# A four-layer graph network on one core: adjacency loaded by casting DMAs, two passes moved to ScalarE, and separate instruction lists for the ends

## The chip, the cores and the metric

One NeuronCore of a Trainium2 chip runs the whole program. The metric is the device time of one execution in microseconds (us); lower is better. A kernel's time is the median of its runs. Engines are named as in the profile: PE (TensorE, matmuls), PEld (its weight loads), DVE (VectorE), ACT (ScalarE), POOL (GpSimd), SP (SyncE, which here only issues DMAs).

## What is computed

There are 16 independent graphs of 512 nodes with 128 features and an integer adjacency matrix of 512 x 512 per graph. Every graph passes four layers, each wrapped in a residual and a layer norm:

```
x = ln(x + transformer(x, adj))        # 8 heads; edge allowed if adj or adj^T > 0, or self; FFN of 512
x = ln(x + gat(x, adj))                # softmax over leaky_relu(el[i] + er[j], 0.2) where adj > 0
x = ln(x + relational(x, adj))         # sum over r = 1..4 of (adj == r) @ x @ W[r], plus a bias
x = ln(x + conv2(x, adj))              # twice: elu(x @ root + b + ((adj == 1)^T @ x / degree) @ near)
```

## The kernel before, in words

Nodes lie on the 128 partitions in four tiles; a graph's features are one [128, 4 x 128] tile, an adjacency matrix one [128, 4 x 512] tile. The work on a graph is cut into some 120 named steps in three roles. Role "attn" is the attention: per head and row tile one S step (scores, L509), whose maximum DVE takes (L884); two M steps, which turn 16 maxima each, negate them on ACT and send them by a small DMA into a row of q_pack (L458); 32 T steps (L525 and L527, the shifted scores with the edge mask added by an identity matmul), whose exponential ACT takes (L730); 8 V steps (L542). Role "mid" is the rest of the transformer and the GAT. Role "late" is the relational layer and the two convolutions. Role "next" prepares the next graph: projections, adjacency, the bounce of q and k through DRAM into q_pack and k_pack.

**Order.** Each engine has one list written out by hand (PE_ORDER, ACT_ORDER, DVE_ORDER, POOL_ORDER, SP_ORDER, L99 to L144). `program` (L93) repeats it for every iteration i; a step works on graph i - lag, so while attention runs on graph i, mid runs on graph i - 1 and late on graph i - 2. In the first and last iterations the same list is used, with the steps left out whose graph does not exist. Engines run their lists strictly in order and wait on semaphores. S, T and M share a ring of three PSUM banks in PE's order; a bank is free again when DVE (S) or ACT (T, M) has read it.

**Adjacency.** SP loads adj as int32 into the one buffer adj_in (L426), DVE clamps and casts it to bf16 codes (L839, "codes.0"). Then SP loads the transposed matrix into the same buffer (L429, after waiting for codes.0) and DVE casts it too ("codes.1"). SP spills both bf16 matrices to DRAM (L430, L433) and reads them back two iterations later for the late role (L438, L442). "barred" (L852, L856, L862) makes the attention mask of both, "no_edge" (L846) the GAT's mask, "rel_mask" (L984) and "is_one" (L988) the late masks.

**Packing.** "bounce" (L446) writes q and k in two parts to DRAM; "pack" (L454) reads them back into q_pack and k_pack, eight DMAs of 128 KB for heads 0 to 3 (pack.0, needed by S.0) and eight for heads 4 to 7 (pack.1, needed by S.16). On SP, pack.0 stands behind M.1, x, adjT and the first spill; pack.1 follows it and waits until all T steps of the graph before are done; then come adj and the store of the output (L463).

**GAT.** DVE takes row maxima of the masked scores (L936) into big_b, adds el (L945), takes max(0.2 x, x) (L957), and makes the shift of the softmax from the maxima (L943, L949, L953). ACT takes the exponential with row sums (L760). **ELU.** DVE takes min(pre, 0) (L1021), ACT the exponential (L800), DVE max(exp - 1, pre) (L1024). **Layer norms.** DVE: bn_stats (L897), bn_aggr (L902); POOL: add of eps (L1087), power -0.5 (L1092); DVE: the scaling (L907). POOL also makes residual operands, x_bo and x_b2 among them (L1098, L1099), between rstd.2 and rstd.3 of role mid.

Of the kernel before, what the change touches and what calls it, by code (L numbers as in the profile page):

```python
# [112 lines left out]
""")
ACT_ORDER = order("""
    attn.T.22@1 attn.T.23@1 attn.T.24@1 attn.T.25@1 attn.T.26@1 attn.T.27@1 attn.T.28@1 attn.C.0@1 attn.T.29@1
    attn.T.30@1 attn.T.31@1 mid.high.0@2 mid.C.1 late.agg.0 mid.back.0 next.proj.0 late.agg.1 late.agg.2 late.agg.3
    next.proj.1 mid.z.0 mid.ff1.0 mid.ff1.1 mid.ff1.2 mid.ff1.3 attn.M.0 late.degree.0 late.high.0 attn.T.0 late.y3.0
    attn.T.1 late.near.0 attn.T.2 attn.T.3 attn.T.4 attn.T.5 attn.T.6 attn.T.7 late.elu.0 late.part.0 mid.y1.0
    late.part.1 attn.T.8 attn.T.9 mid.h.0 mid.h.1 attn.T.10 late.h1.0 attn.T.11 late.near.1 attn.T.12 attn.T.13
    mid.gat_exp.0 mid.gat_exp.1 mid.gat_exp.2 mid.gat_exp.3 attn.T.14 attn.M.1 attn.T.15 mid.gat_turn.0 mid.gat_turn.1  # L120
    mid.gat_turn.2 mid.gat_turn.3 attn.T.16 attn.T.17 attn.T.18 attn.T.19 attn.T.20 late.elu.1 attn.T.21
""")
DVE_ORDER = order("""
    late.pre.0@3 mid.stats.2@2 late.elu_low.0@3 mid.moments.2@2 attn.S.24@1 late.elu.0@3 mid.apply.2@2 late.part.0@3
    attn.S.25@1 attn.S.26@1 attn.S.27@1 late.part.1@3 mid.gat_max.0@2 mid.gat_max.1@2 mid.gat_max.2@2 mid.gat_max.3@2
    attn.S.28@1 mid.gat_top.0@2 mid.gat_e.0@2 mid.gat_e.1@2 mid.leaky.0@2 mid.leaky.1@2 attn.S.29@1 mid.gat_e.2@2
    mid.gat_e.3@2 mid.leaky.2@2 mid.leaky.3@2 attn.S.30@1 attn.S.31@1 late.rel_mask.0 attn.no_edge.0@1 late.rel_mask.1
    next.codes.0@0 late.is_one.0 late.root.1@3 late.pre.1@3 late.elu_low.1@3 late.elu.1@3 late.resid.1@3
    late.stats.1@3 mid.gat_inv.0@2 mid.resid.3@2 mid.stats.3@2 mid.moments.3@2 next.codes.1@0 mid.apply.3@2
    mid.low.0@2 next.barred.0@0 next.barred.1@0 next.barred.2@0 late.moments.1@3 attn.S.0 attn.S.1 mid.ctx.0 attn.S.2  # L130
    late.rel_mask.2 attn.S.3 attn.S.4 late.rel_mask.3 attn.S.5 next.proj.0 mid.resid.0 mid.stats.0 attn.S.6
    mid.moments.0 late.apply.1@3 attn.S.7 attn.S.8 attn.S.9 mid.apply.0 attn.S.10 attn.S.11 attn.S.12 late.resid.0
    attn.S.13 late.stats.0 attn.S.14 attn.S.15 next.proj.1 late.moments.0 attn.S.16 late.apply.0 next.proj.2 attn.S.17
    late.low.0 mid.resid.1 mid.stats.1 mid.moments.1 late.degree.0 attn.S.18 attn.S.19 mid.apply.1 attn.S.20 attn.S.21
    late.root.0 attn.S.22 attn.S.23
""")
# [1037 lines left out]
```

## Time and profile before

| what | us |
|---|---|
| median of 3 runs (range) | 1278.43 (1278.06 to 1288.14) |
| the profiled execution itself | 1286.03 |
| its span, first to last instruction | 1284.2 |
| outside the span | 1.8 |
| busy in the span: PE, DVE, ACT, POOL | 1194.9, 1034.0, 642.1, 280.0 |

A row of a group gives line, engine, operation, output<-inputs and count, then busy time and the mean in ns, then the engine's idle time before it and what ended most of it. Matmuls are pipelined and the end of one is modelled: the distance from start to start tells how fast PE works, not its busy share.

### The profile page before, as it was taken

How to read it: one execution, taken by the hardware profiler on the slowest of the kernel's cores; microseconds unless marked ns; L12 is line 12 of the kernel's file. 1: busy time of each engine (PE TensorE's matmuls, PEld its weight loads, DVE VectorE, ACT ScalarE, POOL GpSimd, SP SyncE). 2: the span in 40 equal slices, each digit the busy share in tenths (PEclk: the TensorE clock that was granted, in tenths of full speed). 3: DMA queues.
4: the chain of work that ended last, by engine and by line, in shares of the span. 5: the costliest groups of instructions: out<-in, count | busy, mean ns of one | idle time of the engine just before them, and what ended most of it. 6: DMA issues, size and time to landing. Idle time of an engine off the chain costs nothing. (4 is left out here: it accounts for less than half of the span.)

```text
span 1284.2 us, 20536 instructions
## 1 busy us (share of the span) xinstructions
PE 1194.9 (93%) x6788; PEld 733.9 (57%) x6788; DVE 1034.0 (81%) x3255; ACT 642.1 (50%) x1300; POOL 280.0 (22%) x313
## 2 busy tenths in 40 slices
PE   2989999998999999999999999999999999999674
PEld 1444466565656665666656665665656665656442
DVE  3646599896989889898988889797989889895634
ACT  0242646464564646465564646455464646465422
POOL 2002111312313031312312031322313031312210
PEclk9997899999999999999999999999999999999877
DMA  8382543527263342627273342627263342510000
GB/s 257 98 153 93 112 120 86 97 93 154 83 136 120 100 100 98 139 91 156 83 141 116 94 94 97 152 91 157 83 136 120 98 95 90 114 51 25 26 8 9
DMA packets 52138, 133.80 MB, mean 104 GB/s; under 512 B 8128, under 2 KB 8768, under 8 KB 47808
## 3 DMA queue, kind: packets, MB, share of 16 engines
q1 hardware_dynamic: 52032, 132.49, 41.2%
q8 instruction: 54, 0.88, 0.3%
q14 instruction: 52, 0.43, 0.1%
HBM read 94.45 MB, written 37.75 MB: 103 GB/s over the span
## 5 line engine op out<-in xcount | busy, mean ns | idle before, releaser
L884 DVE CUSTOM_DVE_ANT_0 ring<-ring,barred 128x512 f32<-128x512 f32 x512 | 347.4, 709 | 41.2 <-PE ring L509 36.4
L730 ACT ACTIVATE probs<-ring 128x512 f32<-128x512 f32 x512 | 283.0, 599 | 165.8 <-PE ring L527 165.5
L509 PE MATMUL ring<-k_pack,q_pack 65*128 65x512 f32 x512 | 247.2, 526 | 30.9 <-DMA k_pack<-bounce 26.3
L525 PE MATMUL ring<-q_pack,k_pack 66*128 66x512 f32 x512 | 248.4, 519 | 2.5 <-DVE maxima L884 1.4
L527 PE MATMUL ring<-barred,ident 128*128 128x512 bf16 x512 | 204.6, 400 | 0.0
L509 PEld LDWEIGHTS ring<-k_pack,q_pack 65*128 65x128 f32 x512 | 98.0, 201 | 88.5 <-issue 36.7
L525 PEld LDWEIGHTS ring<-q_pack,k_pack 66*128 66x128 f32 x512 | 100.3, 196 | 48.3 <-issue 14.2
L542 PE MATMUL C_bank<-probs,values 128*32 128x512 f32 x1024 | 126.2, 611 | 0.8 <-ACT probs L730 0.8
L1098 POOL TENSOR_TENSOR x_bo_y<-x_nat,rows 128x512 f32<-128x512 f32 x16 | 20.5, 1278 | 453.9 <-DVE resid_mid L966 390.8
L527 PEld LDWEIGHTS ring<-barred,ident 128*128 128x128 bf16 x512 | 50.7, 99 | 106.6 <-issue 98.0
L630 PE MATMUL B_bank<-is_rel,part_hi 128*128 128x512 f16 x256 | 100.9, 394 | 11.4 <-DVE part_lo L971 10.7
L791 ACT ACTIVATE agg_T<-B_bank 128x512 f32<-128x512 f32 x64 | 38.2, 597 | 142.6 <-PE B_bank L630 142.6
L630 PE MATMUL B_bank<-is_rel,part_lo 128*128 128x512 f16 x256 | 100.7, 393 | 0.0
L1087 POOL TENSOR_TENSOR spread_mid<-moments_mid,eps_tile 128x4 f32<-128x4 f32 x64 | 15.9, 248 | 302.5 <-DVE moments_mid L902 302.5
L884 DVE DVE_READ_ACCUMULATOR2_ANT maxima<- 128x1 f32 x512 | 74.1, 145 | 0.0
L487 PEld LDWEIGHTS B_bank<-wts,late_T 128*128 128x128 f32 x512 | 66.0, 192 | 7.6 <-issue 5.9
L487 PE MATMUL B_bank<-wts,late_T 128*128 128x128 f32 x512 | 67.9, 277 | 1.6 <-ACT late_T L797 1.6
L639 PEld LDWEIGHTS B_bank<-wts,agg_T 128*128 128x128 f32 x512 | 66.5, 193 | 4.5 <-issue 0.3
L612 PEld LDWEIGHTS A_pair<-h_ext,big_a 128*128 128x128 f32 x512 | 66.7, 197 | 2.2 <-ACT big_a L764 1.1
L639 PE MATMUL B_bank<-wts,agg_T 128*128 128x128 f32 x512 | 67.9, 276 | 0.0
L612 PE MATMUL A_pair<-h_ext,big_a 128*128 128x128 f32 x512 | 66.5, 279 | 0.7 <-ACT big_a L764 0.7
L1092 POOL TENSOR_TENSOR rstd_mid<-spread_mid,half_tile 128x4 f32<-128x4 f32 x64 | 64.9, 1015 | 5.0
(135 smaller groups left out, 2123.2 us busy)
## 6 DMA issues: line engine op xcount, KB each, us to landing
adj_in<-adj SPq DMA_DIRECT2D x16, 1024.0 KB, 9.2
adj_in<-adjT SPq DMA_DIRECT2D x16, 1024.0 KB, 6.5
codes_dram<-codes SPq DMA_DIRECT2D x32, 512.0 KB, 7.0
q_pack<-bounce SPq DMA_DIRECT2D x128, 128.0 KB, 7.3
k_pack<-bounce SPq DMA_DIRECT2D x128, 128.0 KB, 8.1
codesT_late<-codes_dram SPq DMA_DIRECT2D x16, 512.0 KB, 4.3
is_one<-codes_dram SPq DMA_DIRECT2D x16, 512.0 KB, 3.2
x_turned<-xT SPq DMA_DIRECT2D x16, 256.0 KB, 4.7
```

The source lines that it names most:

```text
L487: last = nc.tensor.matmul(nat(dst)[:, t, :], srcT[:, t * P:(t + 1) * P], wt, start=True, stop=True)
L509: nc.tensor.matmul(bank_of(g, "S", n)[:, :], q_pack[0:ONE_ROW + 1, h, t * P:(t + 1) * P], k_pack[0:ONE_ROW + 1, h, :], start=True, stop=Tr ...
L525: nc.tensor.matmul(bank_of(g, "T", n)[:, :], k_pack[:, h, kt * P:(kt + 1) * P], q_pack[:, h, :], start=True, stop=False)
L527: nc.tensor.matmul(bank_of(g, "T", n)[:, :], ident16[:, :], barred[p][:, kt, :], start=False, stop=True).then_inc(shifted, 1)
L542: last = nc.tensor.matmul(C_bank[j * SLOT:(j + 1) * SLOT, :], values[p][:, kt, grp * GROUP + j, :], probs[n % 4][:, j, :], start=(kt == 0) ...
L612: last = nc.tensor.matmul(nat(A[0])[:, n, :], big_a[:, jt, n * P:(n + 1) * P], h_ext[:, jt, 0:DIM], start=(jt == 0), stop=(jt == TILES - 1))
L630: last = nc.tensor.matmul(B[0], part[:, mt, :], is_rel[r % 2][:, mt, :], start=(mt == 0 and k == 0), stop=(mt == TILES - 1 and k == 1))
L639: last = nc.tensor.matmul(nat(B[1])[:, t, :], agg_T[n % 2][:, t * P:(t + 1) * P], w("rel", (RELATION[n] - 1) * P, RELATION[n] * P), start= ...
L730: nc.scalar.activation(probs[slot % 4][:, j, :], bank_of(g, "T", n)[:, :], ACT.Exp, scale=SCALE).then_inc(exped, 1)
L791: nc.scalar.activation(agg_T[n % 2][:, :], B[0], ACT.Copy, scale=1.0 / UP).then_inc(agg_in, 1)
L884: nc.vector.tensor_tensor_reduce(out=bank, in0=bank, in1=barred[p][:, n % TILES, :], scale=1.0, scalar=-3e38, op0=ALU.add, op1=ALU.max, ac ...
L1092: nc.gpsimd.tensor_tensor(rstd[role][:, :], spread[role][:, :], half_tile[:, :], ALU.pow).then_inc(rstd_ready[role], 1)
```

## The change

- adj_in, the casts on DVE, the spills and the read-backs go. POOL issues two DMAs per graph that load adj and its transpose from int32 in DRAM straight into bf16 tiles. There are four buffers for adj (codes) and three for the transpose (codesT), one semaphore each. "is_one" compares in place in codes. In the steady list POOL issues them behind late.rstd.1 and ahead of x.
- GAT: the add of el and the leaky pass become one ACT Prelu with el as bias; shift values are made on ACT too. The values of the attention (v) are copied by ACT without their bias, which is folded into the row "bo" at the start.
- ELU: the biases c1 and c2 are raised by 1, so that pre is larger by 1; ACT takes exp(pre - 1), DVE max(min(exp, 1), pre), which is the ELU plus 1. The 1 is taken off again in the casts and copies that follow; in the last layer the norm removes it.
- Every engine has a list for the ramp (iterations up to 2), a new steady list (iterations 3 to 14) and a list for the drain. In the ramp list T.0 to T.13 of a graph lie between its S.18 and S.31, and pack.0 follows M.1 directly. In the steady SP list the order is xT, bounce, x, M.1, pack.0, store, pack.1, M.0; barred.0 and barred.1 stand ahead of the end of the GAT; POOL's mid.rstd.3 and late.rstd.1 stand ahead of the loads and x.

```diff
-def program(table):
-    return [(role, what, n, i - lag) for i in range(-2, GRAPHS + 4) for role, what, n, lag in table
-            if 0 <= i - lag < GRAPHS and not (role == "next" and i == lag)]
+FIRST_STEADY, LAST_STEADY = 3, 14
+def program(ramp, table, drain):
+    steady = [(role, what, n, i - lag) for i in range(FIRST_STEADY, LAST_STEADY + 1) for role, what, n, lag in table]
+    return ramp + steady + drain
...
 POOL_ORDER = order("""
-    mid.y2.0@3 mid.rstd.0@2 mid.x1.0@2 late.rstd.0@3 mid.rstd.1@2 mid.y1.0@2 mid.rstd.2@2 mid.x.0 mid.rstd.3@2
-    late.rstd.1@3
+    mid.y2.0@3 mid.rstd.0@2 mid.x1.0@2 late.rstd.0@3 mid.rstd.1@2 mid.y1.0@2 mid.rstd.2@2 mid.rstd.3@2 late.rstd.1@3
+    next.adj.0 next.adj.1 mid.x.0
 """)
 SP_ORDER = order("""
-    attn.M.0@1 mid.codesT.0@2 next.bounce.0@0 next.bounce.1@0 next.spill.0@1 next.xT.0 mid.codes.0@2 attn.M.1@1
-    attn.x.0@1 next.adjT.0@0 next.pack.0@0 attn.pack.1 next.adj.0 late.store.0@3
+    next.xT.0 next.bounce.0@0 next.bounce.1@0 attn.x.0@1 attn.M.1@1 next.pack.0@0 late.store.0@3 attn.pack.1 attn.M.0
 """)
...
-                    nc.vector.tensor_scalar(codes[n][:, :, :], adj_in[:, :, :], 0.0, RELS + 1.0, ALU.max,
-                                            ALU.min).then_inc(coded, 1)
...
+            def load_codes(g, n):
+                if n == 0:
+                    if g >= 4:
+                        pool.wait_ge(near_done, g * 2 - 6)
+                    nc.gpsimd.dma_start(codes[g % 4][:, :, :].rearrange("p t n -> p (t n)"),
+                                        adj[g]).then_inc(codes_in[g % 4], 16)
+                else:
+                    if g >= 3:
+                        pool.wait_ge(rel_mask, g * 4 - 8)
+                    nc.gpsimd.dma_start(codesT[g % 3][:, :, :].rearrange("p t n -> p (t n)"),
+                                        adjT[g]).then_inc(codesT_in[g % 3], 16)
...
+                if what == "leaky":
+                    act.wait_ge(gat_maxed, g * 4 + (n + 1))
+                    act.wait_ge(h_in, g * 2 + (n // 2 + 1))
+                    nc.scalar.activation(big_b[:, n, :], big_b[:, n, :], ACT.Prelu, bias=h_ext[:, n, DIM:DIM + 1],
+                                         alpha=ALPHA).then_inc(gat_leaky, 1)
...
+                    nc.scalar.activation(act_out[:, :, :], pre[:, :, :], ACT.Exp,
+                                         bias=minus_one[:, :]).then_inc(pre_exp, 1)
...
-                if what == "elu_low":
-                    dve.wait_ge(pre_ready, g * 2 + (n + 1))
-                    nc.vector.tensor_scalar(act_out[:, :, :], pre[:, :, :], 0.0, None, ALU.min).then_inc(pre_low, 1)
                 if what == "elu":
                     dve.wait_ge(pre_exp, g * 2 + (n + 1))
-                    nc.vector.scalar_tensor_tensor(act_out[:, :, :], act_out[:, :, :], -1.0, pre[:, :, :], ALU.add,
+                    nc.vector.scalar_tensor_tensor(act_out[:, :, :], act_out[:, :, :], 1.0, pre[:, :, :], ALU.min,
                                                    ALU.max).then_inc(elu_ready, 1)
```

The new steady list of DVE around the turn of an iteration, and of PE and ACT around the GAT, which the prediction speaks of:

```
DVE ... mid.apply.3@2 late.moments.1@3 mid.low.0@2 next.barred.2@0 attn.S.0 attn.S.1 mid.ctx.0 late.rel_mask.2 attn.S.2
    attn.S.3 attn.S.4 late.rel_mask.3 late.apply.1@3 attn.S.5 mid.resid.0 ...
ACT ... mid.h.0@2 mid.leaky.0@2 attn.T.11@1 mid.h.1@2 mid.leaky.1@2 mid.leaky.2@2 mid.leaky.3@2 mid.gat_top.0@2
    late.near.1@3 attn.T.12@1 attn.T.13@1 mid.gat_exp.0@2 ...
```

## Rows read from the trace of the kernel before

**Rows 1.** The page, part 1: busy time of each engine.
```profile
PE 1194.9 (93%) x6788; PEld 733.9 (57%) x6788; DVE 1034.0 (81%) x3255; ACT 642.1 (50%) x1300; POOL 280.0 (22%) x313
```

**Rows 2.** Windows: us, busy and count by engine, PE clock, DMA share, GB/s.
```profile
30.10:86.80 56.70, 49.85 (x175) 22.61 (x175) 29.88 (x76) 20.15 (x38) 2.53 (x2) 1.00 0.53 119
86.80:159.10 72.30, 66.68 (x301) 37.10 (x301) 47.57 (x149) 30.00 (x59) 13.48 (x15) 0.81 0.46 112
...
525.80:597.10 71.30, 71.23 (x424) 44.47 (x425) 63.84 (x203) 39.30 (x82) 17.15 (x19) 1.00 0.46 115
...
1174.50:1234.50 60.00, 43.31 (x254) 31.68 (x250) 36.92 (x127) 21.23 (x43) 13.59 (x17) 0.88 0.07 23
1234.50:1284.20 49.70, 28.29 (x124) 15.59 (x124) 17.72 (x56) 11.00 (x22) 4.86 (x7) 0.74 0.03 11
```

**Rows 3.** Timeline of PE: start us, us, instruction; spacing where nothing is awaited.
```profile
601.09 0.38 PE L630 MATMUL B_bank<-is_rel,part_hi 128*128 128x512 f16 x1
601.30 0.38 PE L630 MATMUL B_bank<-is_rel,part_lo 128*128 128x512 f16 x1
...
604.81 1.05 PE L639 MATMUL B_bank<-wts,agg_T 128*128 128x128 f32 x8
...
1100.39 3.64 PE L542 MATMUL C_bank<-probs,values 128*32 128x512 f32 x32
```

**Rows 4.** Groups of PE by line, the first and the last of 29.
```profile
L525 PE MATMUL ring<-q_pack,k_pack 66*128 66x512 f32 x512 | 248.4, 519 | 2.5 <-DVE maxima L884 1.4 <-DMA q_pack<-shift 0.7
...
L702 PE MATMUL A_pair<-cols,wts 128*128 128x1 f32 x2 | 0.4, 282 | 0.0
```

**Rows 5.** Timeline of the head and the first turn: SP's issues, S.0 on PE.
```profile
15.34 0.33 SPq L429 DMA_DIRECT2D adj_in<-adjT  x1
...
30.11 1.19 PE L509 MATMUL ring<-k_pack,q_pack 65*128 65x512 f32 x2 [13.29 <-DMA k_pack<-bounce]
...
70.88 0.43 SPq L429 DMA_DIRECT2D adj_in<-adjT  x1
...
86.76 1.10 PE L509 MATMUL ring<-k_pack,q_pack 65*128 65x512 f32 x3 [3.56 <-DMA k_pack<-bounce]
```

**Rows 6.** Timeline of ACT in T.16 to T.31 of the first graph.
```profile
72.35 6.49 ACT L730 ACTIVATE probs<-ring 128x512 f32<-128x512 f32 x13 [2.21 <-PE ring L527]
```

**Rows 7.** Groups of DVE by line: the maxima, and four that the change takes away.
```profile
L884 DVE CUSTOM_DVE_ANT_0 ring<-ring,barred 128x512 f32<-128x512 f32 x512 | 347.4, 709 | 41.2 <-PE ring L509 36.4 <-issue 1.4 <-DVE barred L862 0.2
...
L957 DVE SCALAR_TENSOR_TENSOR big_b<-big_b 128x512 f32<-128x512 f32 x64 | 41.3, 688 | 0.0
L839 DVE TENSOR_SCALAR codes<-adj_in 128x2048 bf16<-128x2048 int32 x32 | 41.0, 1282 | 11.6 <-DMA adj_in<-adjT 11.2 <-issue 0.3
...
L945 DVE TENSOR_SCALAR big_b<-big_b,h_ext 128x512 f32<-128x512 f32 x64 | 29.3, 483 | 0.0
...
L1021 DVE TENSOR_SCALAR act_out<-pre 128x512 f32<-128x512 f32 x32 | 13.4, 420 | 0.6
```

**Rows 8.** Groups of ACT by line.
```profile
L760 ACT ACTIVATE big_b<-big_b,gat_low 128x512 f32<-128x512 f32 x64 | 45.3, 717 | 1.6 <-DVE big_b L957 1.6
...
L716 ACT ACT_TABLE_LOAD x1 | 1.3, 1283 | 7.6 <-PE C_bank L495 7.6
```

**Rows 9.** Timeline of POOL near the end of a GAT.
```profile
662.82 1.28 POOL L1098 TENSOR_TENSOR x_bo_y<-x_nat,rows 128x512 f32<-128x512 f32 x1 [25.70 <-DVE resid_mid L966]
664.05 2.32 POOL L1099 TENSOR_TENSOR x_b<-x_nat,rows 128x512 f32<-128x512 f32 x1
```

**Rows 10.** Timeline of DVE in the same stretch.
```profile
664.02 1.22 DVE L839 TENSOR_SCALAR codes<-adj_in 128x2048 bf16<-128x2048 int32 x1
...
667.66 0.60 DVE L907 TENSOR_SCALAR x_y<-resid_mid,moments_mid,rstd_mid 128x128 f32<-128x128 f32 x2 [2.43 <-POOL rstd_mid L1092]
```

**Rows 11.** The pack loads (line L454): who waited, and issue to landing.
```profile
  PE ring L509: 26.3, 9
...
DMA to landing us min/median/max: 3.1/7.5/13.7
```

More of the change, by code:

```diff
@@ L113 @@
-""")
-ACT_ORDER = order("""
[L115 to L121, printed above, removed]
@@ L122 @@
-""")
-DVE_ORDER = order("""
[L124 to L135, printed above, removed]
@@ L136 @@
-""")
+    attn.V.4@1 attn.V.5@1 attn.V.6@1 mid.V.7 attn.S.0 attn.S.1 late.agg.0 late.agg.1 mid.turn_ctx.0 late.agg.2
+    attn.S.2 attn.S.3 attn.S.4 late.agg.3 mid.turn_back.0 late.rel.0 attn.S.5 mid.wo.0 late.agg.4 late.agg.5 attn.S.6
+    attn.S.7 attn.S.8 late.rel.1 next.proj.0 late.agg.6 late.agg.7 attn.S.9 attn.S.10 late.rel.2 mid.turn_z.0
+    attn.S.11 late.rel.3 attn.S.12 mid.ff1.0 next.proj.1 attn.S.13 attn.S.14 mid.ff1.1 attn.S.15 mid.ff1.2 mid.ff1.3
+    attn.S.16 attn.S.17 attn.M.0 next.proj.2 mid.ff2.0 mid.ff2.1 mid.ff2.2 mid.ff2.3 attn.T.0 attn.S.18 attn.T.1
@@ L145 @@
+""")
+SP_DRAIN = order("""
+    attn.x.0@14 next.bounce.0@15 next.bounce.1@15 attn.M.1@14 next.pack.0@15 attn.pack.1@15 attn.x.0@15
+    late.store.0@12 attn.M.0@15 attn.M.1@15 late.store.0@13 late.store.0@14 late.store.0@15
+""")
+SP_PROGRAM = program(SP_RAMP, SP_ORDER, SP_DRAIN)
 NORM = ("stats", "moments", "apply")
@@ L387, in wait_bank, with steps @@
                 eng.wait_ge(signal, USES[u][2] * per + count)
-        def steps(eng, table, piece):
-            for role, what, n, g in program(table):
+        def steps(eng, pieces, piece):
+            for role, what, n, g in pieces:
                 piece(role, g, g % 2, what, n)
@@ L468, in _ @@
             piece("next", 0, 0, "pack", 0)
[L469 to L470 removed]
+            steps(sp, SP_PROGRAM, piece)
             sp.wait_ge(stored, 16 * GRAPHS)
[L472 removed]
             sp.wait_ge(bounced, 64 * GRAPHS)
@@ L710, in piece @@
             def piece(role, g, p, what, n):
-                if what == "proj":
+                if what == "proj" and n == 2:
+                    act.wait_ge(v_proj, g + 1)
+                    nc.scalar.activation(values[p][:, :, :, 0:HEAD],
+                                         C_bank[:, :].rearrange("p (t h d) -> p t h d", t=TILES, h=HEADS),
+                                         ACT.Copy).then_inc(v_ready, 1)
+                if what == "proj" and n < 2:
                     if n == 0 and not first(g):
@@ L798, in piece @@
                 if what == "elu":
-                    act.wait_ge(pre_low, g * 2 + (n + 1))
-                    nc.scalar.activation(act_out[:, :, :], act_out[:, :, :], ACT.Exp).then_inc(pre_exp, 1)
+                    act.wait_ge(pre_ready, g * 2 + (n + 1))
+                    if n == 0 and not first(g):
+                        act.wait_ge(resid_ready["late"], g * 2)
+                    nc.scalar.activation(act_out[:, :, :], pre[:, :, :], ACT.Exp,
+                                         bias=minus_one[:, :]).then_inc(pre_exp, 1)
                 if what == "part":
@@ L803, in piece @@
                         act.wait_ge(elu_ready, g * 2 + 1)
-                        nc.scalar.activation(h_parts[0], act_out[:, :, :], ACT.Copy).then_inc(part_ready, 1)
+                        nc.scalar.activation(h_parts[0], act_out[:, :, :], ACT.Identity,
+                                             bias=minus_one[:, :]).then_inc(part_ready, 1)
                     else:
@@ L809, in piece @@
                     act.wait_ge(h1_turned, g + 1)
-                    nc.scalar.activation(late_T[0][:, :], B[1], ACT.Copy).then_inc(h1_in, 1)
+                    nc.scalar.activation(late_T[0][:, :], B[1], ACT.Identity, bias=minus_one[:, :]).then_inc(h1_in, 1)
             act.wait_ge(qkv_in, 32)
+            act.wait_ge(pool_consts, 3)
             for n in range(2):
                 piece("next", 0, 0, "proj", n)
+            act.wait_ge(values_zeroed, 4)
+            piece("next", 0, 0, "proj", 2)
             act.wait_ge(weights_in, 16)
@@ L924, in mid @@
                     dve.wait_ge(x_bo_ready, g + 1)
+                    if not first(g):
+                        dve.wait_ge(normed["mid"], g * 4)
                     nc.vector.tensor_tensor(resid_mid[:, :, :], nat(A[1]), x_bo_y1[:, :, :],
```

363 lines of the change are left out of this document (256 added, 107 removed).

## The prediction

> **What bounds the kernel now.** I read the page's engine shares first: PE is called busy 93% of the span, DVE 81%, ACT 50% [rows 1]. Since ends of matmuls are modelled, that 93% is no proof. The windows cut at the first S of successive graphs are the better view [rows 2]: a full graph takes 71.3 us in the middle and holds 424 matmul records, exactly a sixteenth of the 6788 of [rows 1]. The stretches at the ends are different: 30.1 us before the first S [rows 5], then 56.7 us with 175 records, 72.3 us with 301, and a tail of 60.0 + 49.7 us with 254 and 124.
>
> How much of a middle graph is work? The timeline gives the spacing where nothing is waited for [rows 3]: 0.21 to 0.22 us for a single-pass record of 512 columns (601.30 - 601.09), 0.11 for a 128-column f32 record (eight end 1.05 us after the first start; less the last one's own 0.27, over seven), 0.11 for a record of V (3.64/32). Counted over the 29 groups of PE [rows 4] a graph has 148 single-pass records (32.0 us), 64 of V (7.1), 198 short f32 ones (21.8) and 14 of 512 columns in two passes (6.0): 67 us. The last graph's S.0 follows the V row at 1104.0, and the third graph's is at 159.1: 13 intervals of 72.7 us on average. So about 5.5 us a graph are switching between kinds of operands and waiting; I put half of that to the switching, an estimate. DVE, with 63.84 of 71.3 us [rows 2], is a close second but not the bound. The ends have far more to give: the 159.1 us of the ramp hold 476 records after the first S, little more than one graph's.
>
> **Head.** S.0 of graph 0 starts at 30.11, after PE idled 13.29 us for k_pack [rows 5]. The pack loads stand in SP's queue behind the transposed adjacency (issued 15.34) and a spill. With those two gone from the queue the eight loads start at the same 16.3 us; eight at about 0.95 us each would end near 24. The casting loads now read 1 MB more in the first microseconds beside weights and x; that may delay q and k by 0 to 4 us (an estimate, no row shows it). I take 2, S.0 at 26: -4.
>
> **Ramp, first graph.** 56.7 us now. The old list spreads S.16 to S.31 among absent steps; T.16 only starts at 72, then 13 exponentials take 6.49 us, 0.50 each [rows 6]. The last stop is pack.0 of the next graph: the adjacency goes out at 70.88, right after M.1's DMA, pack.0 after that, and S.0 starts at 86.76 after 3.56 us idle for k_pack [rows 5]. In the new list: 16 S at DVE's 0.68 us (347.4/512, [rows 7]) with two projections' DVE steps, 12.5 us; the way of M.0 through ACT and a small DMA, 3; 16 T (two records each) with 13 S and a projection on PE, 45 records at 0.22 and the switching, 13; the way of M.1 with V between, 3; 16 T at ACT's 0.50, 8; with V after S.0, the sum is 39.5. pack.0 follows M.1 directly and is in before T.31. I take 40: -17.
>
> **Ramp, second graph.** 72.3 us for 301 records, at a mean clock of 0.81 of full speed [rows 2]. The new order has the same steps, denser: S.0 to S.15 with the first half of mid, about 22; to T.0 3.5; T.0 to T.15 with the GAT's front 19; M.1 to T.31 12; V 3.6. I take 60: -12. Bounds 50 (its records at full clock) to 72.
>
> **Middle, 13 intervals.** DVE loses per graph two casts (2 x 1.282), four adds of el (29.3/16 = 1.8), four leaky passes (41.3/16 = 2.6), two minima (13.4/16 = 0.8) [rows 7], the copy of the values and two tiny operations (about 1.0, an estimate from groups of the same sizes): 8.8 us, so 64 becomes 55. ACT gains four Prelus at the 0.717 of L760 [rows 8], the nearest row (same tile, same kind of bias), the values (between 0.5 and 0.7) and some 0.5 of small ones and biases: 4 us on 39.3. Neither sets the interval; PE's 67 us and its switching (about 2.7) do. What can go is the rest, some 3 us a graph. One part is S.0 waiting for pack.0: 26.3 us in 9 waits [rows 11], 16.8 of it in the two of [rows 5], so 9.5 in the middle; it goes, as pack.0 loses two transfers ahead of it. Another is the end of the GAT: rstd.3 stood on POOL behind x_b2, and DVE's scaling waited 2.43 us for it [rows 9, 10]; now it comes first, so agg.0's operands are ready about 2 us sooner. barred.0 and barred.1 no longer stand between them and S.0. Against that, three new waits:
> - POOL's second casting load waits for rel_mask.3, and x waits behind it. Counted along the new lists (five S, ctx and two masks on DVE; eight records of agg twice and turn_ctx on PE) rel_mask.3 ends about 7.5 us after S.0, and mid.resid.0 needs x_bo about 10.7 us after it. The issue of a casting load has no row: below it is SP's issue (0.33 us, [rows 5]), above it the longest POOL row here, 2.32 us [rows 9]. I take 1.3, a usual POOL operation [rows 9]; then x_bo comes at 7.5 + 1.3 + 1.3 = 10.1, just in time, and agg and rel matmuls cover what DVE stalls. At 2.3 it would be 0.4 us late; twice that would be 2.7 us late, 35 us over 13 graphs if nothing covered it.
> - pack.1 stands on SP behind the store, which waits for late.apply.1, about 9 us after S.0. Eight issues (4.5 us, an estimate from the 0.33 to 0.6 us of single ones) and a landing of 7.5 us at the median [rows 11] put the last k_pack near S.0 + 21; S.16 is due near S.0 + 22.5, with some 100 records ahead of it. A casting load runs beside it, so 0 to 2 us of stall; I take 0.5. Were a cast faster than the plain load, this would be nothing.
> - ACT's leaky passes and gat_exp stand before T.12 and T.14. The ring lets PE go on to S.31, near_w and M.1, so I cost it at nothing; uncovered it is 3 us a graph.
>
> Beside DVE's work POOL can be slower: the x_b2 operation took 2.32 us where its twin just before took 1.28, while DVE ran a 1.22 us cast [rows 9, 10]. By that row an issue of POOL next to such DVE work may be 1 us longer, which leaves x_bo 0.8 us late; the agg matmuls still cover it. The Trainium skill ("SBUF — State Buffer", section "SBUF: two separate sides") says that DVE in a two-port mode locks GpSimd out of the ports through which it writes DMA descriptors; the rows agree for a POOL operation, and none shows a descriptor. By that rule both loads' issues wait for DVE, which would add up to the same 1 us a graph, 16 us, if nothing covered it.
>
> Sum of the middle: 72.7 becomes 71.0, -22 over 13 intervals. The bounds are 69.7 (no waits left, -39) and 74 (+17).
>
> **Tail.** The last graph's transformer and GAT take 60.0 us, its late part 49.7 [rows 2], a chain of single steps with PE half idle and a clock of 0.88 and 0.74. The leaky pass follows the maxima on another engine instead of two DVE passes after them (-2.3); the two minima go (2 x 0.42 and a hand-over each, -1); the other late graph's steps no longer hold the chain up where its own list puts them second (-5, from -10 to 0). Together -8.
>
> **Sum.** -4 - 17 - 12 - 22 - 8 = -63 us against the profiled execution: 1286.0 becomes 1223. The median of the runs shown is 7.6 us below that execution, and I carry the difference over: 1278.4 - 63 = 1215.
>
> **Rivals.**
> 1. Only the ends gain. PE's 67 us and its switching stay, and the new waits take what the old ones give back: 1278.4 - 41 = 1237. For it: DVE's relief is on an engine that does not set the interval. Against it: 3 us a graph of named waits.
> 2. Slower: pack.1 starves. Place: SP's list, store before pack.1, with a casting load of 1 MB in flight. Each microsecond that the last k_pack lands after S.0 + 22.5 stops PE for the same time in 13 graphs. If they land as late as the slowest of before, 13.7 us from issue [rows 11], and 2 us more because a load that converts holds the engines longer, that is S.0 + 29: 6.5 x 13 = 85, so 1215 + 85 = 1300. It decides from 63/13 = 4.9 us a graph. For it: the pack loads of before queue on each other and on the adjacency. Against it: 2 MB a graph of spills and read-backs leave the queues.
> 3. Prelu needs other tables than Exp. The trace has one ACT_TABLE_LOAD of 1.283 us for the whole kernel [rows 8], with Exp, Identity, Relu and Copy mixed. With T.11 between the leaky passes it would be four switches a graph, 5.1 us x 16 = 82; about half exposed, since ACT has some 27 us of slack: 1215 + 41 = 1256. The Trainium skill ("ScalarE activation tables: per-element evaluation and per-set limits", section "What a function is on this engine") says the same: functions in different sets are one table load apart, those in one set need no switch; no run here shows in which set Prelu is.
> 4. The change gives less at the head: the cast loads are slow (20 us or more), graph 0's mask is late and S.0's bank is read late: +15, 1230.
>
> **Numbers.** Forecast (1188 to 1240, rival 4 in it) 0.68; better than that, with the interval at 69.7 and a shorter tail, 0.07; rival 1 and its neighbours up to 1262, 0.14; rival 2, 0.07; rival 3, 0.04, half of it within 1%. A measurement of this kernel can tell about 1%, that is 12.8 us: faster than 1265.6 is 0.88, within 1% 0.04, slower 0.08. The range with 8 in 10 is 1184 to 1262, and it takes in the middle's bound of 69.7 and most of the head's and ramp's.
>
> **What would show it.** Right: S.0 of graph 0 before 28 us, of graph 1 near 66, of graph 2 near 126; then intervals of 70 to 71.5 with about 55 us of DVE and 44 of ACT; the last 110 us of the tail near 100; one table load. Wrong: PE waiting at S.16 for k_pack (rival 2), table loads inside the GAT (rival 3), DVE waiting at mid.resid.0 for POOL, or PE idle at T.12 to T.16 for ACT. If the intervals stay above 72 the forecast of the middle is wrong, and if the second S.0 comes after 75 us that of the ramp.

## The result, and the profile after

The changed kernel takes 1297.45 us (median of 4 runs, 1296.46 to 1298.98) beside 1278.33 us for the kernel before on the same chip: ratio 1.0133, 95% interval 1.009 to 1.0176. It is 1.3% slower, which is less than 2% but clear of the noise, where I had forecast 1215 us. The profiled execution took 1296.46 us, with a span of 1294.5.

Part 1 of the page and the windows of the changed kernel answer to [rows 1] and [rows 2] (columns as there).

```profile
PE 1195.2 (92%) x6790; PEld 738.0 (57%) x6790; DVE 968.8 (75%) x3018; ACT 701.0 (54%) x1412; POOL 284.7 (22%) x346
```

```profile
29.10:82.00 52.90, 49.86 (x143) 23.75 (x143) 26.47 (x73) 19.42 (x37) 5.15 (x7) 1.00 0.62 122
82.00:148.20 66.20, 61.42 (x333) 33.58 (x332) 42.42 (x140) 34.85 (x69) 9.96 (x12) 0.97 0.30 58
...
593.00:668.00 75.00, 72.25 (x428) 45.48 (x424) 61.15 (x189) 43.48 (x88) 17.34 (x22) 0.98 0.35 68
603.20:606.20 3.00, 0.29 (x2) 0.00 (x0) 3.00 (x5) 0.45 (x1) 1.97 (x2) 1.00 0.70 139
606.20:609.90 3.70, 3.66 (x11) 2.47 (x12) 3.39 (x15) 0.00 (x0) 1.23 (x2) 0.55 0.84 191
...
1118.30:1294.50 176.20, 140.20 (x790) 89.10 (x786) 104.51 (x351) 76.86 (x156) 38.27 (x45) 0.90 0.05 12
```

The stretches between the first S steps of successive graphs add up to the two spans. The last column is the first experiment below, with one piece moved.

| stretch, us | before | changed | my forecast | e1 |
|---|---|---|---|---|
| head, to the first S.0 | 30.1 | 29.1 | 26 | 29.1 |
| first graph | 56.7 | 52.9 | 40 | 52.1 |
| second graph | 72.3 | 66.2 | 60 | 66.8 |
| middle, 13 intervals | 944.9 | 970.1 | 923 | 915.4 |
| tail | 180.2 | 176.2 | 172 | 174.6 |
| span | 1284.2 | 1294.5 | 1221 | 1238.0 |

Both ends became shorter, though by less than forecast, and the middle became 25 us longer. From the fifth graph on nearly every interval is 75.0 us, to a tenth. An interval that repeats so exactly points to one cause that repeats. The windows show it: between 603.20 and 606.20 PE does 0.29 us of work, and in the 3.7 us after that the granted clock is 0.55, a mean between the 2.4 GHz before and a stretch at 1.2 GHz. On PE's timeline this is one wait, for DVE's maxima:

```profile
606.24 0.54 PE L662 MATMUL ring<-k_pack,q_pack 65*128 65x512 f32 x1 [2.75 <-DVE maxima L1047]
606.59 1.90 PE L792 MATMUL B_bank<-wts,agg_T 128*128 128x128 f32 x8
```

Eight short matmuls take 1.90 us there; in [rows 3] eight took 1.05. DVE's timeline, and under it POOL's, show why the maxima were late:

```profile
599.92 0.69 DVE L1134 TENSOR_SCALAR is_rel<-codesT 128x2048 f16<-128x2048 bf16 x1
600.52 5.00 DVE L1070 TENSOR_SCALAR resid_late<-resid_late,moments_late,rstd_late 128x128 f32<-128x128 f32 x4
605.45 0.69 DVE L1047 CUSTOM_DVE_ANT_0 ring<-ring,barred 128x512 f32<-128x512 f32 x1
```

```profile
600.91 0.53 POOL L1230 DMA_DIRECT2D codesT<-adjT  x1 [6.70 <-DVE is_rel L1134]
601.45 1.28 POOL L1266 TENSOR_TENSOR x_bo_y<-x_nat,rows 128x512 f32<-128x512 f32 x1
602.68 1.28 POOL L1267 TENSOR_TENSOR x_b<-x_nat,rows 128x512 f32<-128x512 f32 x1
603.92 1.25 POOL L1288 TENSOR_TENSOR y_rest<-x_y,rows 128x512 f32<-128x512 f32 x1
```

DVE's four scalings of the late layer's last norm (late.apply.1) take 5.00 us; DVE counts as busy all that time. They end 0.35 us after POOL's third addition. Nearly all of the time is the third of them:

```profile
601.04 4.23 DVE L1070 TENSOR_SCALAR resid_late<-resid_late,moments_late,rstd_late 128x128 f32<-128x128 f32 x1
```

The instructions of this line, with the shortest, median and longest duration in ns:

```profile
L1070 DVE TENSOR_SCALAR y<-resid_late,moments_late,rstd_late x64: 337/342/347, 173.3 to 1266.6; 128x128 f32<-128x128 f32 x64
L1070 DVE TENSOR_SCALAR resid_late<-resid_late,moments_late,rstd_late x64: 315/340/4232, 226.4 to 1291.7; 128x128 f32<-128x128 f32 x64
```

The median is the usual 340 ns and the longest 4232. The group's 64 instructions are busy for 64.4 us, its twin's (y) for 17.8: 46.6 us more, 12 times 3.9, once in each graph of the steady list. What feeds this meeting is the list itself: DVE's rel_mask.3 releases the second casting load on POOL, x stands behind that load, and late.apply.1 stands right behind rel_mask.3 on DVE. So in each of these graphs both engines start together.

The other rows of before: S steps waited for k_pack 26.3 us in 9 waits [rows 11]; after, the same view has one wait, the head's. Prelu (L923) takes what I had taken from [rows 8], and there is still one table load.

```profile
  DMA k_pack<-bounce: 8.3, 1
```

```profile
L923 ACT ACTIVATE big_b<-big_b,h_ext 128x512 f32<-128x512 f32 x64 | 42.6, 719 | 4.7 <-DVE gat_max L1101 4.5
...
L875 ACT ACT_TABLE_LOAD x1 | 1.3, 1283 | 11.1 <-PE C_bank L648 11.1
```

### The profile page after: what moved, and what is told of

It reads as the page before. It is cut to its first block and busy times, and to the rows that moved or that the text cites. A ratio compares the mean times of both kernels' runs of the same rounds, so it can differ in the third digit from the quotient of the medians.

```text
span 1294.5 us, 20372 instructions
## 1 busy us (share of the span) xinstructions
PE 1195.2 (92%) x6790; PEld 738.0 (57%) x6790; DVE 968.8 (75%) x3018; ACT 701.0 (54%) x1412; POOL 284.7 (22%) x346
## 3 DMA queue, kind: packets, MB, share of 16 engines
q1 hardware_dynamic: 38208, 65.31, 24.5%
## 5 line engine op out<-in xcount | busy, mean ns | idle before, releaser
L1047 DVE CUSTOM_DVE_ANT_0 ring<-ring,barred 128x512 f32<-128x512 f32 x512 | 346.2, 705 | 69.2 <-PE ring L662 60.1
L889 ACT ACTIVATE probs<-ring 128x512 f32<-128x512 f32 x512 | 277.9, 597 | 134.1 <-PE ring L680 132.7
L662 PE MATMUL ring<-k_pack,q_pack 65*128 65x512 f32 x512 | 251.5, 540 | 44.1 <-DVE maxima L1047 35.3
L678 PE MATMUL ring<-q_pack,k_pack 66*128 66x512 f32 x512 | 245.1, 524 | 3.8 <-DMA q_pack<-shift 2.5
L792 PE MATMUL B_bank<-wts,agg_T 128*128 128x128 f32 x512 | 73.5, 291 | 0.0
L792 PEld LDWEIGHTS B_bank<-wts,agg_T 128*128 128x128 f32 x512 | 71.0, 205 | 3.6 <-issue 0.3
L640 PEld LDWEIGHTS B_bank<-wts,late_T 128*128 128x128 f32 x512 | 63.3, 193 | 12.4 <-issue 6.2
L1116 DVE SCALAR_TENSOR_TENSOR resid_mid<-A_pair,gat_inv,x_bo_y 128x128 f32<-128x128 f32 x64 | 18.1, 344 | 64.1 <-PE A_pair L765 64.1
L1070 DVE TENSOR_SCALAR resid_late<-resid_late,moments_late,rstd_late 128x128 f32<-128x128 f32 x64 | 64.4, 1068 | 1.4 <-POOL rstd_late L1260 1.4
```

The source lines that it names most:

```text
L640: last = nc.tensor.matmul(nat(dst)[:, t, :], srcT[:, t * P:(t + 1) * P], wt, start=True, stop=True)
L662: nc.tensor.matmul(bank_of(g, "S", n)[:, :], q_pack[0:ONE_ROW + 1, h, t * P:(t + 1) * P], k_pack[0:ONE_ROW + 1, h, :], start=True, stop=Tr ...
L678: nc.tensor.matmul(bank_of(g, "T", n)[:, :], k_pack[:, h, kt * P:(kt + 1) * P], q_pack[:, h, :], start=True, stop=False)
L792: last = nc.tensor.matmul(nat(B[1])[:, t, :], agg_T[n % 2][:, t * P:(t + 1) * P], w("rel", (RELATION[n] - 1) * P, RELATION[n] * P), start= ...
L889: nc.scalar.activation(probs[slot % 4][:, j, :], bank_of(g, "T", n)[:, :], ACT.Exp, scale=SCALE).then_inc(exped, 1)
L1047: nc.vector.tensor_tensor_reduce(out=bank, in0=bank, in1=barred[p][:, n % TILES, :], scale=1.0, scalar=-3e38, op0=ALU.add, op1=ALU.max, ac ...
```

## Experiments

All kernels below compute what the changed kernel computes. Times are medians; each ratio is against the kernel before on the same chip.

**e1: the scaling moved.** One piece of DVE's steady list goes to a place where POOL has nothing to do.

```diff
-    attn.S.0 attn.S.1 mid.ctx.0 late.rel_mask.2 attn.S.2 attn.S.3 attn.S.4 late.rel_mask.3 late.apply.1@3 attn.S.5
+    attn.S.0 attn.S.1 late.apply.1@3 mid.ctx.0 late.rel_mask.2 attn.S.2 attn.S.3 attn.S.4 late.rel_mask.3 attn.S.5
```

> The changed kernel with one piece moved in DVE's steady list: the late layer's last scaling (late.apply.1) goes from behind rel_mask.3 to ahead of mid.ctx.0, where POOL has nothing to do. Theory A (DVE's scaling is held for as long as POOL's next operations run): its four operations take 1.1 us in place of 5.00, PE's wait of 2.9 us thirteen us after S.0 goes, and with it the stretch at a granted clock of 0.55 that follows it; the interval of 75.0 us becomes 71 to 72.2, and the time 1297.4 - 12 x 2.9..3.8 = 1252 to 1263. Rival B (the GAT's leaky and exp passes on ScalarE ahead of T.12 and T.14 are what costs 2 to 3 us a graph): the interval stays at 74.5 to 75 and the time above 1290. Rival C (the casting loads slow everything through DMA): likewise above 1290.

Measured: 1239.72 us, ratio 0.9646 (0.958 to 0.9712). The scaling in DVE's timeline, and the windows:

```profile
573.22 1.11 DVE L1070 TENSOR_SCALAR resid_late<-resid_late,moments_late,rstd_late 128x128 f32<-128x128 f32 x4
```

```profile
29.10:81.20 52.10, 48.94 (x142) 23.51 (x143) 26.49 (x73) 19.36 (x37) 5.15 (x7) 0.62 0.63 125
...
570.90:641.50 70.60, 70.55 (x429) 44.55 (x425) 57.11 (x189) 43.56 (x88) 17.35 (x22) 1.00 0.37 72
...
607.90:627.90 20.00, 19.95 (x120) 11.48 (x120) 16.20 (x48) 17.81 (x39) 1.22 (x2) 1.00 0.08 17
```

The four operations take 1.11 us, the interval is 70.3 in most graphs (70.6 in this one) at a granted clock of 1.00, and the span is 56.5 us shorter: 54.7 in the middle, 1.6 in the tail and little at the start. Theory A holds, and by more than I expected. B and C fall: ScalarE's passes and the casting loads are all still there.

**e2 and e3: fewer additions beside the scaling.** Here DVE's list stays as in the changed kernel, and POOL's additions leave instead.

```diff
 # POOL's steady list, e2
-    next.adj.0 next.adj.1 mid.x.0
+    next.adj.0 mid.x.0 next.adj.1
 # e3: y2 too (taken from the front of the list; moved in the lists of ramp and drain as well)
-    next.adj.0 next.adj.1 mid.x.0
+    next.adj.0 mid.x.0 mid.y2.0@2 next.adj.1
```

> The changed kernel with POOL's x additions (x_bo, x_b2) ahead of the second casting load in its steady list, so that they run beside S.0 and the scaling has the load's issue and one addition (y2) beside it in place of the issue and three. Theory A: the scaling takes 5.00 - 2 x 1.27 = about 2.5 us, PE's wait shrinks from 2.9 to under 0.5 us, interval 71.5 to 72.6, time 1256 to 1268. If one addition were enough to hold DVE as long as three do, or if another thing costs the time: 75 and 1297.

> As the run before, and y2 also goes ahead of the second casting load: beside the scaling stands the load's issue alone. Theory A, if an issue (0.53 us on POOL) holds DVE as an addition does: the scaling takes 1.1 to 1.7 us; if it doesn't: 1.1 us. Interval 71 to 72.2, time 1252 to 1264. If the issue with its descriptors is what holds DVE (and the additions only lie beside it by chance), the scaling stays at 4 to 5 us and the time at 1297.

Measured: e2 1248.14 us, ratio 0.9701 (0.962 to 0.9782), interval 70.9 to 71.0 in most graphs; e3 1242.92 us, ratio 0.9661 (0.9579 to 0.9742), interval 70.3 to 70.9; both times are 8 to 9 us below the range that I expected. For each, the timeline of POOL, then of DVE, first of e2:

```profile
581.91 0.57 POOL L1230 DMA_DIRECT2D codesT<-adjT  x1 [4.16 <-DVE is_rel L1134]
582.50 1.28 POOL L1288 TENSOR_TENSOR y_rest<-x_y,rows 128x512 f32<-128x512 f32 x1
```

```profile
581.52 2.60 DVE L1070 TENSOR_SCALAR resid_late<-resid_late,moments_late,rstd_late 128x128 f32<-128x128 f32 x4
```

and of e3:

```profile
581.67 0.59 POOL L1230 DMA_DIRECT2D codesT<-adjT  x1 [3.37 <-DVE is_rel L1134]
```

```profile
581.29 1.10 DVE L1070 TENSOR_SCALAR resid_late<-resid_late,moments_late,rstd_late 128x128 f32<-128x128 f32 x4
```

The scaling takes 1.10 us beside the issue alone, 2.60 with one addition and 5.00 with three: each of the two more costs 1.2 us, the spacing of additions on POOL. So the issue of a casting load alone does not hold DVE; the additions do, for as long as they follow each other.

**e8: the wait filled.** The collision stays, and PE gets useless work while it waits.

```diff
-    attn.S.7 attn.S.8 late.rel.1 next.proj.0
+    attn.S.7 attn.F.6 attn.S.8 late.rel.1 next.proj.0
+                if what == "F":
+                    pe.wait_ge(ctx_copied, g * 2)
+                    for _ in range(n):
+                        nc.tensor.matmul(C_bank[:, 0:256], ident, w("ff1", 0, 256), start=True, stop=True)
```

> The changed kernel as it is, scaling not moved, with six matmuls of constants (256 columns, two passes, 0.43 us each at full clock) in PE's steady list between S.7 and S.8, where it waits 2.9 us; nothing reads what they write, the computation is the same. DVE's scaling still takes 5.00 us. Theory J (of the 4.7 us that the interval of 75.0 has over e1's 70.3, 2.9 is the wait and the rest the granted clock of 0.55 in the 3.7 us that follow): no stretch below 1.00 follows, the interval becomes 73.2 to 73.8, the time 1297.4 - 12 x 1.2..1.8 = 1276 to 1283. Rival K (the clock falls for another reason, and the rest of the 4.7 us is late operands): 75.0 or more and 1297 or more.

Measured: 1278.55 us, ratio 1.0008 (0.9977 to 1.0038).

```profile
586.30:659.60 73.30, 73.12 (x435) 46.74 (x436) 60.89 (x189) 43.50 (x88) 17.32 (x22) 1.00 0.36 70
596.50:599.50 3.00, 2.83 (x14) 2.12 (x12) 3.00 (x5) 0.40 (x1) 1.94 (x2) 1.00 0.71 142
599.50:603.20 3.70, 3.69 (x20) 2.25 (x20) 3.39 (x15) 0.00 (x0) 1.23 (x2) 1.00 0.97 204
```

```profile
L1074 DVE TENSOR_SCALAR resid_late<-resid_late,moments_late,rstd_late 128x128 f32<-128x128 f32 x64 | 64.6, 1073 | 1.4 <-POOL rstd_late L1264 1.4
```

The interval falls from 75.0 to 73.3, as theory J has it. DVE's scalings are as long as in the changed kernel (64.6 us in all, there 64.4), but PE, which does not stand idle, goes on at full clock. So of the 4.7 us a graph some 3.0 are the wait and 1.7 the lower clock behind it; 3.7 us at 0.55 lack 3.7 x 0.45 = 1.7 us of full speed.

**e7: the leaky pass back on DVE**, on top of e1 (both the additions of el and the leaky operations, and the two small ones on the row maximum, at the places of the kernel before).

```diff
 # DVE's steady list; ACT's loses mid.leaky.0 to .3 and mid.gat_top.0
-    mid.gat_top.0@2 attn.S.30@1 attn.S.31@1
+    mid.gat_top.0@2 mid.gat_e.0@2 mid.gat_e.1@2 mid.leaky.0@2 mid.leaky.1@2 attn.S.30@1
+    mid.gat_e.2@2 mid.gat_e.3@2 mid.leaky.2@2 mid.leaky.3@2 attn.S.31@1
```

> The early scaling of e1, with the GAT's leaky pass (four additions and four leaky operations, and the row maximum's two) back on DVE, as in the kernel before, at the place it had there. Theory H (DVE's relief does not set the interval, PE does; the leaky pass is only worth its chain): DVE's busy time per graph rises by 4.4 to 61.5 us, the interval stays within 70.3 to 71.5, the time 1240 to 1254, most of it from the tail. Rival I (DVE's relief is what gives the interval of 70.3): 72.5 or more, 1268 and above.

Measured: 1294.29 us, ratio 1.0136 (1.0057 to 1.0214), interval 72.8 to 73.9. Theory H, mine, falls, and rival I holds. PE waits for a maximum that stands behind the leaky operations, 1.8 to 2.1 us in every graph, and in every second graph the clock falls after it, so that the interval goes to and fro between 72.9 and 73.9:

```profile
644.10 0.50 PE L658 MATMUL ring<-k_pack,q_pack 65*128 65x512 f32 x1 [1.76 <-DVE maxima L1033]
```

```profile
630.70:650.70 20.00, 18.24 (x96) 10.26 (x97) 19.54 (x55) 12.13 (x27) 1.22 (x2) 0.91 0.01 2
```

```profile
644.10:648.00 3.90, 3.90 (x18) 2.10 (x22) 3.90 (x8) 2.94 (x9) 0.00 (x0) 0.66 0.00 0
```

In the 20 us of the GAT's front DVE is busy for 19.54 us; in e1's row for the same 20 us (607.90 to 627.90) for 16.20. In the kernel before, with other lists, DVE was as full in the same 20 us:

```profile
634.10:654.10 20.00, 19.93 (x123) 11.14 (x121) 19.69 (x57) 13.67 (x31) 1.22 (x2) 1.00 0.11 34
```

Over a whole graph DVE was busy for 63.84 of 71.3 us [rows 2], and that mean hid a stretch in which it had almost no time left. But there PE was busy for 19.93 us at full clock: a full DVE did not stop it. In e7's list it does. In that list the move to ScalarE is worth some 3 us a graph: 13 intervals take 957.0 us in e7 and 915.4 in e1. The rest of the 55 us between the two spans lies mostly in the second graph (4.9) and the tail (6.9).

**e4, e5 and e10: PE kept busy in the first graph**, on top of e1, by matmuls of constants into a bank that nothing reads at that time.

```diff
+            def warm(n):
+                for _ in range(n):
+                    nc.tensor.matmul(B[0][:, 0:256], ident, w("ff1", 0, 256), start=True, stop=True)
...
+            warm(11)                        # e4: 22
             steps(pe, PE_PROGRAM, piece)
-    attn.S.0@0 attn.S.1@0
+    attn.S.0@0 attn.F.1@0 attn.S.1@0 attn.F.1@0          # and so on to S.15; e4: F.2
-    attn.M.0@0 attn.S.17@0 attn.S.18@0 next.proj.2@1
+    attn.M.0@0 attn.S.17@0 attn.F.3@0 attn.S.18@0 next.proj.2@1 attn.F.4@0      # e4: F.6 each
```

> The early scaling of the first run, and in the first graph PE is kept busy: 22 matmuls of constants of 256 columns (two passes) ahead of S.0, two after each of S.0 to S.15 and twelve while M.0 is under way; nothing reads what they write. The computation is the same. Theory D (the ramp misses my forecast because PE still runs at 1.2 GHz, 0.44 us a record of 512 columns between 49 and 70 us, as it had been idle for most of the time before): records of S and T are 0.22 us apart from S.0 on, T.0 to T.15 takes 13 to 15 us in place of 21.5, S.0 of the second graph comes 6 to 9 us earlier (73 to 76 in place of 82), and the time is 6 to 9 us below the first run. Rival E (the 0.44 us are set by something else, for example loads in flight or the exponentials): the spacing stays, the extra matmuls cost 0 to 10 us.

> The early scaling of e1 again, with fewer extra matmuls than e4, which were too many (S.0 came at 33.4 instead of 29.1, and two after each S made S.0 to S.15 19 us long): 11 ahead of S.0, one after each of S.0 to S.15, seven while M.0 is under way. Theory D (PE's pace after a long idle stretch is what my forecast of the ramp left out): S.0 of the first graph at 29 to 30, T.0 to T.15 in 15 us in place of 21.5, S.0 of the second graph at 74 to 76 in place of 81.2, time 5 to 7 us under e1's 1239.7: 1233 to 1235. Rival: the ramp is set by a chain (M.0's transfer, exponentials) whatever PE's pace: 1239 to 1241.

Measured: e4 1243.07 us, ratio 0.9656 (0.9602 to 0.971), no gain where I had expected 6 to 9 us under e1: its matmuls delayed S.0 to 33.4 and stretched S.0 to S.15, and ate what the faster T steps gave. e5 1237.01 us, ratio 0.9693 (0.9614 to 0.9773), with runs from 1230.86 to 1244.92. The pace, on PE's timeline of the changed kernel:

```profile
51.00 0.65 PE L680 MATMUL ring<-barred,ident 128*128 128x512 bf16 x1
51.09 0.99 PE L678 MATMUL ring<-q_pack,k_pack 66*128 66x512 f32 x1
51.88 0.65 PE L680 MATMUL ring<-barred,ident 128*128 128x512 bf16 x1
```

and of e5, then e5's windows of the first two graphs:

```profile
48.62 0.39 PE L686 MATMUL ring<-barred,ident 128*128 128x512 bf16 x1
48.82 0.50 PE L668 MATMUL ring<-k_pack,q_pack 65*128 65x512 f32 x1
49.16 0.40 PE L684 MATMUL ring<-q_pack,k_pack 66*128 66x512 f32 x1
49.40 0.39 PE L686 MATMUL ring<-barred,ident 128*128 128x512 bf16 x1
```

```profile
28.00:72.90 44.90, 43.08 (x186) 25.78 (x189) 26.70 (x73) 19.00 (x37) 5.16 (x7) 1.00 0.73 145
72.90:137.90 65.00, 60.34 (x329) 32.48 (x332) 42.41 (x140) 34.89 (x69) 9.98 (x12) 1.00 0.32 61
```

Two records of 512 columns take 0.88 us in the changed kernel (51.88 - 51.00), which is the pace of 1.2 GHz; e5's stand at 0.24 where nothing is waited for. T.0 to T.16 takes 24.9 us in the changed kernel, 24.0 in e1 and 18.1 in e5, and the first graph 44.9 instead of e1's 52.1. Since e5's runs spread, and e1 had run on another chip, I ran e1 and e5 again side by side.

> The kernel of e1 once more, beside the next one on the same chip, since e5's runs spread over 14 us. 1238 to 1245.

> The kernel of e5 once more. Its trace had S.0 of the second graph 8.3 us earlier than e1 and kept that to the end (span 1228.9 against 1238.0). If this holds beyond one execution, the median is 6 to 9 us under that of e9; if e5's single profiled execution was a good one by chance, the two medians agree within 3 us.

Measured: e9 1242.07 us, ratio 0.969 (0.9661 to 0.972); e10 1238.51 us, ratio 0.9662 (0.9628 to 0.9695). The gain is 3.6 us, between the two guesses, and the two intervals overlap. e10's profiled execution shows where the rest can go:

```profile
29.50:74.40 44.90, 43.23 (x188) 25.68 (x188) 26.72 (x73) 18.95 (x37) 5.15 (x7) 1.00 0.73 146
74.40:149.10 74.70, 68.92 (x333) 37.92 (x332) 42.72 (x141) 35.16 (x69) 9.94 (x12) 0.84 0.28 53
```

The first graph takes 44.9 again, but the second 74.7 at a granted clock of 0.84, where e5, on another chip, had 65.0 at 1.00 with the same program. In that graph PE still has gaps, and in one execution its clock falls and in another it doesn't. The six runs of e10, all on one chip, differ in the same way: three took 1235.12 to 1236.91 us at a mean clock of 0.983 or 0.984, three 1240.11 to 1242.24 at 0.977.

**e6: the first casting loads issued later**, on top of e1, behind POOL's two large memsets.

```diff
-            for n in range(2):
-                load_codes(0, n)
             nc.gpsimd.memset(eps_tile[:, :], EPS).then_inc(pool_consts, 1)
...
             nc.gpsimd.memset(k_pack[PACK:SHIFT_ROW + 1, :, :].bitcast(F32), 1.0).then_inc(pack_consts, 1)
+            for n in range(2):
+                load_codes(0, n)
```

> The early scaling of e1, and the first graph's two casting loads are issued behind the two large memsets on POOL (near 10 us in place of 1.2). Theory F (the head came at 29.1 in place of my 26 because these loads stand beside the small load of the columns, which landed 3.5 us later than before): the first projection starts at 5.4 in place of 8.95, S.0 at 25.5 to 26.5, time 2.5 to 3.5 us under e1: 1236 to 1237. Rival G (what counts is the pack loads beside the traffic that is left; the moved loads then slow these): S.0 at 28.5 to 31, time 1239 to 1242.

Measured: 1244.41 us (1241.16 to 1250.04), ratio 0.9753 (0.9683 to 0.9822). The profile is of the execution of 1250.04 us; its PE's and its SP's timeline:

```profile
4.81 2.07 PE L648 MATMUL C_bank<-x_turned,wts 128*128 128x512 f32 x2 [4.81 <-DMA cols<-vec_cols]
...
31.96 1.62 PE L662 MATMUL ring<-k_pack,q_pack 65*128 65x512 f32 x3 [15.28 <-DMA k_pack<-bounce]
```

```profile
13.51 0.32 SPq L601 DMA_DIRECT2D bounce<-k_lo  x1
21.81 1.73 SPq L609 DMA_DIRECT2D q_pack<-bounce  x4
```

Half of theory F is right: the first projection starts at 4.81 instead of 8.88. But the loads then run beside the bounce of q and k, whose last part was issued at 13.51; the packing that waits for it starts at 21.81, and S.0 at 31.96, 3 us later than in e1 and past the end of what rival G expected. In this execution the megabytes cost time at either place. The median is no better than e1's (1239.72, and 1242.07 in e9, on other chips), and the runs spread too much to call it worse.

## Why the prediction was wrong, point by point

**Middle: the step that failed.** I forecast intervals of 71.0 and got 75.0. Without the collision they are 70.3 (e1), so the other terms hold in sum, though not one by one (below). The failed step is in the first of my three new waits: I counted POOL's chain along the new lists to the operand that mid.resid.0 needs, and asked only who waits for its end. The chain itself was right: rel_mask.3 ended 7.6 us after S.0 (forecast 7.5), the issue took 0.53 us (bounds 0.33 to 2.32, taken 1.3), and x_bo was ready 9.7 us after S.0 (forecast 10.1). What I did not ask was what DVE executes in those 4 us: the next piece in its list is a scaling of f32 tiles in SBUF. It cost 4.7 us a graph in place of the nothing that I had put there: some 3.0 us of PE waiting and 1.7 us of a slower clock behind it (e8).

The rows for it were there. [rows 9, 10] show a POOL addition that took 1 us longer beside a DVE cast, and I read them in one direction: DVE holds, POOL waits. The runs show the other one: POOL holds, DVE waits, and a late DVE stops PE. The page that I cited for the first, the Trainium skill's "SBUF — State Buffer", says in its section "Who interferes with whom" that issue order decides which of the two blocks, and lists `tensor_scalar` among the operations that can take the shared ports. The trace agrees that the block is total: the held scaling ends 0.1 us after POOL's last addition. It differs on the length: by the page the loser waits for the one instruction in front of it, which would be 1.7 us here (601.04, when the third scaling starts, to 602.73); it waited out three POOL instructions, 4.23 us. Nor do the recorded starts show the order: the scaling starts 0.41 us before the first addition (601.45), longer than the 0.34 us that it usually takes, and it is so in all 12 graphs. In between POOL issues the casting load, which alone holds nothing (e3); what holds the scaling until the first addition starts stays open.

So the direction of the whole forecast hung on one DVE piece in one list. My slower rival had another place (pack.1 behind the store) and would have shown as PE waiting for k_pack. There is no such wait, so its 1300 us came near the measured time by chance.

**The other two waits.** pack.1 behind the store: I took 0.5 us; S.16 waits for k_pack in no graph. ACT's leaky passes ahead of T.12 and T.14: I took nothing, and e1 with its intervals of 70.3 leaves little room for more.

**"Neither sets the interval"** gave DVE's relief no price. That was wrong for these lists: e7 shows some 3 us a graph for the leaky pass, where a stretch of 20 us has DVE busy for 98% of the time and PE waits for it. With the leaky pass on DVE the 13 intervals take 957.0 us, more than the 944.9 of before, so no run shows what the two waits that I meant to remove (for pack.0 and at the end of the GAT) are worth by themselves. That the sum of the middle came out near without the collision (71.0 against 70.3) is in part luck, since it had nothing for this.

**First graph: pace.** Forecast 40, measured 52.9. By steps: S.0 to M.0 14.2 (forecast 12.5), M.0's way 5.8 (3), T.0 to T.16 24.9 (16), T.16 to the next S.0 8.0 (8). The large miss is "45 records at 0.22": at that point PE still ran at 0.44 a record, after it had idled for most of the first 29 us. With PE kept busy (e5) the steps are 12.9, 6.0, 18.1 and 8.0: its pace explains most of the miss, but not M.0's way, and why that takes twice the forecast stays open. [rows 2] gave a clock of 1.00 for this stretch, and the changed kernel's window does as well, but that is no measurement: the trace of before has no clock record ahead of 60.1 us and that of the changed kernel none ahead of 70.7, and the view counts time without a record as full clock. The distances between records show the pace there, and they did in the kernel before too (0.88 us for two records from 55.10 to 55.98). e1's trace has records from 21.1 us on: the clock is at 1.2 GHz from 24.5 to 68.9, and the row says 0.62.

**Second graph.** Forecast 60, measured 66.2. e5 at full clock has 65.0, by steps 22.4 (22), 3.0 (3.5), 20.0 (19), 15.4 (12) and 4.2 (3.6): my 12 us from M.1 to T.31 left out the GAT's turns and sums, which PE and ACT do between the T steps (the first graph, which has none, took 10.8 for the same stretch; no run tests this alone). The before's 72.3 us were at a clock of 0.81 [rows 2]; e10 shows that this alone can be worth 10 us, so part of the 6 us gained here need not be the change's.

**Head.** Forecast 26, measured 29.1. PE's timeline of the kernel before, then PE's and SP's of the changed kernel:

```profile
5.40 2.07 PE L495 MATMUL C_bank<-x_turned,wts 128*128 128x512 f32 x2 [5.40 <-DMA cols<-vec_cols]
```

```profile
8.88 2.07 PE L648 MATMUL C_bank<-x_turned,wts 128*128 128x512 f32 x2 [8.88 <-DMA cols<-vec_cols]
...
29.08 1.19 PE L662 MATMUL ring<-k_pack,q_pack 65*128 65x512 f32 x2 [8.33 <-DMA k_pack<-bounce]
```

```profile
19.70 1.73 SPq L609 DMA_DIRECT2D q_pack<-bounce  x4
```

The casting loads delay the columns: the first projection starts 3.5 us later, near the end of my 0 to 4, of which I took 2, and e6 shows that without these loads beside it it starts at 4.81; the pack loads, issued from 19.70, take 9.4 us where I had 7.7.

**Tail.** Forecast -8, measured -4.0, and -5.6 in e1. The bounds of its third term were 0 to -10; I took the middle. No run separates the three terms, so which of them was too large stays open.

**Rivals.** Prelu needs no other table. My slower rival added 2 us because a converting load would hold the DMA engines longer; no run shows that. The converting load of adjT lands 5.2 us after its issue at the median in the changed kernel and 8.0 in e1, beside other traffic; the plain load of before took 6.5. The gain is not from the ends alone (the rival at 1237), though e1's time of 1240 looks like it: of the 46 us between e1's span and that of before (1284.2 - 1238.0), 17 come from the head, the first two graphs and the tail, and 29.5 from the middle.

## What to carry to other kernels

Before a piece is moved on one engine of the pair DVE and POOL, write down for that time what the other one executes: here an f32 scaling from SBUF to SBUF that met a run of POOL additions ended when the run ended, and DVE's maxima and PE's ring waited behind it. A share averaged over an interval does not say who bounds it; cut the interval into stretches of 20 us, and where an engine is nearly full ask whether PE waits for it there: at 98% DVE stopped PE in e7 and did not in the kernel before. When PE waits, price the slower clock behind the wait as well: in the changed kernel it cost half as much again.

## What I had not expected of the hardware

- One DVE operation of 340 ns was held for 4.23 us by three POOL additions in a row (1.84 us by one), and the profile shows it as busy time, not as a wait: what gives it away is the maximum of a group far above its median. The issue of a casting load on POOL did not hold DVE's scaling (1.10 us in e3, 1.11 in e1 without it), and took 0.59 us beside it, 0.53 without.
- After PE idled for 2.75 us its granted clock was 0.55 over the next 3.7 us, and e8 shows that matmuls in the gap prevent that. In e7, after 1.76 us of idling in each case, it was 0.66 over 3.9 us in one graph and 1.00 in the graph before. The Trainium skill ("TensorE: Matmul & The Clock Gate", section "Part 1: The HAM clock gate") says that the clock follows how busy PE was; the trace agrees.
- The same program took 65.0 or 74.7 us for its second graph, at a granted clock of 1.00 or 0.84 (e5 and e10, on two chips).
- Two casting loads of 512 KB (as stored) near the start delay a 9 KB load by 3.5 us, or, issued 7 us later, in e6's profiled execution, the end of a bounce by some 6 us (8.3 us from its last issue to the first pack load, 2.1 in the changed kernel).
